# Decoder state kept summed in PSUM with a running bias column; second norm's scale and shift folded into the first MLP weights; context copies given to other engines and banks

### What does this kernel compute?

```python
h = einsum('blv,dv->bld', x, Win) + bin
for each of the 4 layers:
    y = silu(layernorm(h, l1w, l1b))
    y = sconv(y, ...)                      # a complex scan along the 64 positions
    h = h + y * scl
    y = layernorm(h, l2w, l2b)
    y = silu(einsum('bld,fd->blf', y, w1) + b1)
    h = h + einsum('blf,df->bld', y, w2) + b2
y = einsum('blv,dv->blv', layernorm(h, lnl_w, lnl_b), Wout) + bout
x = layernorm(x + y)
x = layernorm(x + autocorrelation_attention(x, ctx, ctx))   # needs three transforms of ctx
x = layernorm(x + mxfp4(x) @ mxfp4(weight).T + bias)
```

### What was edited?

The state is never taken out of PSUM: the input projection writes straight into `XC`, all later sums go on top, and the biases that are not in it are held in a column `base[:, l]` for each layer (the centred input bias plus the second biases of the layers below), which readers add: ScalarE as the bias of its squares, VectorE in one `scalar_tensor_tensor` (add, then multiply). The copy to `H` and the centring matmul from `H` go. The second norm's scale is multiplied into `w1d` once by GpSimd, and its shift is put through the first MLP weights by eight one-column matmuls and added to `b1`; the four layers' weights are loaded at the start and no longer in turn. A fourth bank serves the context transforms, and the copies move: VectorE has four in a slot, ScalarE two, in other places.

```diff
-LANE_BANK = (6, 7, 5)
+LANE_BANK = (6, 7, 5, 4)
...
-        for f, lane in enumerate((0, 1, 1 + t % 2)):
+        for f, lane in enumerate((0, 1 + 2 * (t % 2), 2)):
...
-        w1d = sb("w1d", [P, 2 * F])
+        w1d = sb("w1d", [P, DEPTH * F])
+        base = sb("base", [P, DEPTH + 1])
...
-        HB = [bank(b) for b in (4, 5, 2, 0)]
+        HB = [bank(b) for b in (4, 2, 0, 5)]
...
 # SyncE
-            layer_weights(0)
+            for l in range(DEPTH):
+                layer_weights(l)
...
 # TensorE, slot
                 if first:
                     context_pair(2 * m)
-                    pe.wait_ge(s_h, m + 1)
-                    mm(XC[s], mat(CENTER), H[:, s * N:(s + 1) * N], start=True, stop=False, skip_group_check=True)
                     context_rest(2 * m)
+                if m == 0:
+                    pe.wait_ge(s_base, 1)
+                    for k in range(DEPTH):
+                        pe.wait_ge(s_w1[k], 32)
+                        for j in range(2):
+                            at = 8 + 2 * k + j
+                            last = mm(bank(2)[:, at:at + 1], w1d[0:D, k * F + j * P:k * F + (j + 1) * P],
+                                      raw[0:D, LN2_B * DEPTH + k:LN2_B * DEPTH + k + 1], start=True, stop=True)
+                    last.then_inc(s_b1, 1)
...
 # ScalarE, slot
-                    a(SQ[s], H[:, s * N:(s + 1) * N], ACT.Square).then_inc(s_sq1, 1)
+                a(SQ[s], XC[s], ACT.Square, bias=base[:, m // 2:m // 2 + 1]).then_inc(s_sq1, 1)
...
-                if first:
+                if m == 0:
                     context_copied(act, copy, 2 * m, 0)
+                    context_copied(act, copy, 2 * m, 2)
...
 # GpSimd, once
+            pool.wait_ge(s_b1, 1)
+            for l in range(DEPTH):
+                g_.tensor_scalar(w1d[:, l * F:(l + 1) * F], w1d[:, l * F:(l + 1) * F],
+                                 raw[:, LN2_W * DEPTH + l:LN2_W * DEPTH + l + 1], None, ALU.mult).then_inc(s_w1s, 1)
...
 # VectorE, slot
+                if second:
+                    context_copied(dve, v_.tensor_copy, 2 * m - 2, 1)
...
-                    tt(XN[s], h, RS[s], ALU.mult).then_inc(s_xn1, 1)
+                    stt(XN[s], XC[s], base[:, l:l + 1], RS[s], ALU.add, ALU.mult).then_inc(s_xn1, 1)
...
-                if first:
-                    context_copied(dve, v_.tensor_copy, 2 * m, 1)
                 if second:
+                    context_copied(dve, v_.tensor_copy, 2 * m - 1, 1)
                     dve.wait_ge(s_rs2, m)
-                    do(tt(XN[o], XC[o], RS[o], ALU.mult))
-                    ts(XN[o], XN[o], column(lo, LN2_W), column(lo, LN2_B), ALU.mult, ALU.add).then_inc(s_xn2, 1)
-                if first:
+                    stt(XN[o], XC[o], base[:, lo:lo + 1], RS[o], ALU.add, ALU.mult).then_inc(s_xn2, 1)
+                if first and second:
                     context_copied(dve, v_.tensor_copy, 2 * m, 2)
+                    context_copied(dve, v_.tensor_copy, 2 * m, 0)
...
-                if second and not early:
-                    dve.wait_ge(s_mlp, m)
-                    dve.wait_ge(s_sq1, m + 2)
-                    ts(ho, XC[o], column(lo, B2), None, ALU.add).then_inc(s_h, 1)
-                if first:
-                    context_copied(dve, v_.tensor_copy, 2 * m + 1, 1)
```

More of the change, by code:

```diff
@@ L227, in build @@
                              "s_xlate", "s_wq_in"))
-        s_w1 = [sem(f"s_w1_{k}") for k in range(2)]
+        s_w1 = [sem(f"s_w1_{k}") for k in range(DEPTH)]
         s_cform = [sem(f"s_cform{k}") for k in range(len(LANE_BANK))]
@@ L234, in build @@
         s_dve, s_actc, s_pool = sem("s_dve"), sem("s_actc"), sem("s_pool")
-        (s_zero, s_eps, s_mag, s_tanh, s_winc, s_bc, s_idb, s_winmm, s_h, s_sq1, s_var1, s_rs1, s_xn1, s_silu, s_scan,
+        (s_zero, s_eps, s_mag, s_tanh, s_winc, s_bc, s_idb, s_winmm, s_b1, s_base, s_b1sum, s_w1s, s_sq1, s_var1, s_rs1, s_xn1, s_silu, s_scan,
          s_xc, s_sq2, s_var2, s_rs2, s_xn2, s_w2c, s_hidmm, s_act, s_mlp, s_hn) = (
-            sem(n) for n in ("s_zero", "s_eps", "s_mag", "s_tanh", "s_winc", "s_bc", "s_idb", "s_winmm", "s_h",
-                             "s_sq1", "s_var1", "s_rs1", "s_xn1", "s_silu", "s_scan", "s_xc", "s_sq2", "s_var2",
+            sem(n) for n in ("s_zero", "s_eps", "s_mag", "s_tanh", "s_winc", "s_bc", "s_idb", "s_winmm", "s_b1",
+                             "s_base", "s_b1sum", "s_w1s", "s_sq1", "s_var1", "s_rs1", "s_xn1", "s_silu", "s_scan", "s_xc", "s_sq2", "s_var2",
                              "s_rs2", "s_xn2", "s_w2c", "s_hidmm", "s_act", "s_mlp", "s_hn"))
@@ L303, in layer_weights @@
                 for g in range(2):
-                    sp.dma_start(w1d[g * D:(g + 1) * D, l % 2 * F:(l % 2 + 1) * F],
-                                 w1T[bass.ts(l, D), :]).then_inc(s_w1[l % 2], 16)
-            layer_weights(0)
+                    sp.dma_start(w1d[g * D:(g + 1) * D, l * F:(l + 1) * F],
+                                 w1T[bass.ts(l, D), :]).then_inc(s_w1[l], 16)
+            for l in range(DEPTH):
+                layer_weights(l)
             sp.dma_start(X[:, WROW * N:].rearrange("p (t k) -> p t k", t=VC),
@@ L311, in _ @@
                 sp.dma_start(ctx_ring[:, r * N:(r + 1) * N], pair_rows(ctx_in, r // 2, r % 2)).then_inc(s_ctx[r], 16)
-            layer_weights(1)
             sp.wait_ge(s_zero, 1)
@@ L331, in context_rows @@
                 sp.dma_start(ctx_ring[:, r * N:(r + 1) * N], pair_rows(ctx_in, t // 2, t % 2)).then_inc(s_ctx[r], 16)
[L333 to L341, removed]
+            for t in range(CTX_RING, PAIRS):
                 context_rows(t)
@@ L355, in _ @@
             pe.wait_ge(s_cols, 16)
-            mm(ps[:, 3 * N:3 * N + DEPTH], mat(CENTER), raw[:, B2 * DEPTH:(B2 + 1) * DEPTH], start=True, stop=True)
-            mm(ps[:, 3 * N + DEPTH:3 * N + DEPTH + 1], mat(CENTER), raw[:, BIN:BIN + 1], start=True, stop=True,
+            mm(bank(2)[:, 0:DEPTH], mat(CENTER), raw[:, B2 * DEPTH:(B2 + 1) * DEPTH], start=True, stop=True)
+            mm(bank(2)[:, DEPTH:DEPTH + 1], mat(CENTER), raw[:, BIN:BIN + 1], start=True, stop=True,
                ).then_inc(s_bc, 1)
@@ L367, in _ @@
                     for g in range(2):
-                        last = mm(ps[g * D:(g + 1) * D, cc * N:(cc + 1) * N], win_sb[:, c * D:(c + 1) * D],
-                                  piece(4 * (2 * cc + g) + c), start=(c == 0), stop=(c == VC - 1))
+                        last = mm(XC[cc][g * D:(g + 1) * D, :], win_sb[:, c * D:(c + 1) * D],
+                                  piece(4 * (2 * cc + g) + c), start=(c == 0), stop=(c == VC - 1),
+                                  skip_group_check=True)
                 last.then_inc(s_winmm, 1)
@@ L521, in mixed @@
                         pe.wait_ge(s_idb, 1)
-                        transposes(0, l, bank(4))
+                        transposes(0, l, bank(2))
                     for g in range(2):
@@ L537, in slot @@
                     context_rest(2 * m - 1)
+                    if m == 1:
+                        pe.wait_ge(s_b1sum, 1)
                     pe.wait_ge(s_sq2, m)
@@ L551, in slot @@
                 if second:
-                    pe.wait_ge(s_w1[l % 2], 32 * (l // 2 + 1))
+                    pe.wait_ge(s_w1s, l + 1)
                     pe.wait_ge(s_xn2, m)
@@ L555, in slot @@
                         for g in range(2):
-                            mm(hb[2 * j + g], w1d[g * D:(g + 1) * D, l % 2 * F + j * P:l % 2 * F + (j + 1) * P],
+                            if first and j == 1 and g == 1:
+                                lane, before = LANES[2 * m, 2]
+                                pe.wait_ge(s_fe[lane], before + 1)
+                            mm(hb[2 * j + g], w1d[g * D:(g + 1) * D, l * F + j * P:l * F + (j + 1) * P],
                                XN[o][g * D:(g + 1) * D, :], start=True, stop=True).then_inc(s_hidmm, 1)
                 if first:
+                    if second:
+                        pe.wait_ge(s_act, 4 * m - 3)
                     context_pair(2 * m + 1)
@@ L693, in slot @@
                 if m < 2:
-                    act.wait_ge(s_h, m + 1)
-                    a(SQ[s], H[:, s * N:(s + 1) * N], ACT.Square).then_inc(s_sq1, 1)
+                    act.wait_ge(s_base, 1)
+                    act.wait_ge(s_winmm, m + 1)
                 else:
+                    act.wait_ge(s_base, 2)
                     act.wait_ge(s_mlp, m - 1)
-                    a(SQ[s], XC[s], ACT.Square, bias=column(m // 2 - 1, B2)).then_inc(s_sq1, 1)
+                a(SQ[s], XC[s], ACT.Square, bias=base[:, m // 2:m // 2 + 1]).then_inc(s_sq1, 1)
                 if second:
@@ L705, in slot @@
                     act.wait_ge(s_xc, m)
-                    a(SQ[o], XC[o], ACT.Square).then_inc(s_sq2, 1)
+                    a(SQ[o], XC[o], ACT.Square, bias=base[:, l:l + 1]).then_inc(s_sq2, 1)
                     context_copied(act, copy, 2 * m - 1, 2)
@@ L715, in slot @@
```

(51 more changed lines are left out.)

### Where does the old version spend its time?

The page is one execution under the profiler, slowest core; times in us unless marked ns, Lnnn a source line. Parts: engine busy times, 40 slices in busy tenths (PEclk is TensorE's granted clock), DMA queues, the critical chain, the costliest instruction groups (busy, mean ns, idle before and its releaser), DMA issues.

```text
span 333.3 us, 4495 instructions
## 1 busy us (share of the span) xinstructions
PE 279.0 (84%) x1096; PEld 113.2 (34%) x1096; DVE 274.6 (82%) x875; ACT 240.6 (72%) x562; POOL 178.7 (54%) x225
## 2 busy tenths in 40 slices
PE   1694988888898898798999999999999999778633
PEld 1221233233232332243444454455444344422110
DVE  6978989798888986357899999999999999975530
ACT  6054588897898888885678788888988876574424
POOL 1000414104024021203459998999999999997693
PEclk9999799999999999997999999999999999995855
DMA  6999499610220300700000000000000000000003
GB/s 211 396 329 331 169 170 199 153 31 1 82 62 31 126 0 0 126 2 1 2 0 3 0 2 2 31 25 10 32 34 32 31 33 1 32 31 33 31 32 126
DMA packets 14415, 24.56 MB, mean 74 GB/s; under 512 B 2611, under 2 KB 3251, under 8 KB 14390
## 3 DMA queue, kind: packets, MB, share of 16 engines
q1 hardware_dynamic: 12310, 20.09, 18.1%
q0 software_dynamic: 2080, 4.19, 7.4%
HBM read 15.89 MB, written 4.19 MB: 60 GB/s over the span
## 4 chain that ended last, share of the span: by engine, by line
POOL 33%; PE 21%; DVE 17%; ACT 14%; issue 13%; DMA 1%; POOLq 0%; SPq 0%; DVEq 0%; ACTq 0%
POOL big L869 5%; POOL big L875 4%; ACT big L721 4%; POOL big L862 4%; POOL xq L783 4%; POOL big L853 3%; PE ps L378 3%; POOL X L885 3%; POOL big L778 3%; ACT L722 2%; PE ps L539 2%; POOL big L868 2%; PE ps L556 2%; PE ps L534 2%; PE ps L428 2%
## 5 line engine op out<-in xcount | busy, mean ns | idle before, releaser
L613 ACT ACTIVATE big<-X,lnv 128x512 f32<-128x512 f32 x48 | 34.3, 714 | 12.1 <-DVE X L1055 12.0
L1055 DVE SCALAR_TENSOR_TENSOR X<-ps,X 128x512 f32<-128x512 f32 x48 | 31.2, 683 | 13.7 <-PE ps L510 6.6
L378 PE MATMUL ps<-ctx_ring,consts 64*128 64x512 f32 (+1 forms) x96 | 35.1, 622 | 1.6 <-issue 0.8
L1132 DVE TENSOR_TENSOR big<-ps,ctxf 128x512 f32<-128x512 f32 x48 | 30.4, 681 | 3.1 <-PE ps L456 1.6
L428 PEld LDWEIGHTS ps<-consts,big 96*128 96x128 f32 x256 | 30.7, 192 | 6.6 <-DVE big L1090 2.7
L428 PE MATMUL ps<-consts,big 96*128 96x64 f32 x256 | 30.8, 274 | 1.1 <-DVE big L1090 1.1
L777 POOL TENSOR_TENSOR qs<-ends,qs 128x16 int32<-128x16 int32 x20 | 4.3, 217 | 41.2 <-DVE qs L1031 39.9
L794 POOL TENSOR_TENSOR big<-big 128x512 f32<-128x512 f32 x4 | 5.8, 1444 | 38.4 <-DVE big L1163 27.7
L641 ACT ACTIVATE X<-X,lnv 128x512 f32<-128x512 f32 x32 | 25.9, 808 | 0.6
L1120 DVE MATCH_REPLACE8 big<-w,big 128x64 f32<-128x64 f32 x128 | 25.1, 209 | 0.0
L862 POOL TENSOR_TENSOR big<-big 128x512 f32<-128x512 f32 x16 | 20.3, 1267 | 6.4 <-DVE big L1120 6.0
(11 more groups left out here) (174 smaller groups left out, 701.6 us busy)
## 6 DMA issues: line engine op xcount, KB each, us to landing
big<-in_xT_dram SPq DMA_DIRECT2D x4, 1024.0 KB, 9.3
ctx_ring<-in_ctx_dram SPq DMA_DIRECT2D x16, 256.0 KB, 2.9
out_dram<-X SPq DMA_DIRECT2D x16, 256.0 KB, 2.0
X<-in_x_dram SPq DMA_DIRECT2D x2, 1536.0 KB, 12.9
X<-rows_sb POOLq DMA_DIRECT2D x1, 3072.0 KB, 21.8
X<-in_wq_dram SPq DMA_DIRECT2D x1, 1024.0 KB, 7.6
X<-in_x_dram SPq DMA_DIRECT2D x2, 512.0 KB, 4.0
X<-rows_sb POOLq DMA_DIRECT2D x1, 1024.0 KB, 8.1
```

Source lines behind the costliest of these rows:

```text
L378: mm(bank(LANE_BANK[lane]), mat((CY_0, CY_1, CY_C)[f])[half, :], ctx_ring[half, r * N:(r + 1) * N], start=True, stop=True).then_inc(s_cfor ...
L613: squared[k, n] = chain(a(JUNK[k], row(n), ACT.Square, bias=st[:, 0:1], scale=-float(V), accum_out=st[:, 2:3]))
L1055: stt(row(m), bank(b), 0.0, row(m), ALU.add, ALU.add, accum_out=st[:, 0:1]).then_inc(s_sum[k], 1)
L1132: tt(PW[b], bank(to), ctxf[:, at:at + N], ALU.mult).then_inc(s_pw, 1)
```

### How long did it take before?

| | |
|---|---|
| median of 3 runs | 335.15 us (334.29 to 335.39) |
| the profiled execution | 335.48 us, span 333.3 us |
| mean granted TensorE clock | 0.951 |
| busy | PE 279.0 us (84%), DVE 274.6 us (82%), ACT 240.6 us (72%), POOL 178.7 us (54%) |
| chain that ended last | POOL 33%, PE 21%, DVE 17%, ACT 14%, issue 13% of the span |
| first to last MLP activation of the slots | 42.71 us (slot 1) to 122.90 us (slot 7) |

### What was expected?

The prediction took a loop of waits between engines, with no engine full, to pace the decoder slots. It summed 335.15 - 5.5 (slots) - 3.5 (entry) to about 326 us, range 322.8 to 329.6.

### Did it help?

The kernel now needs 2.7% less time.

The changed kernel took 324.89 us (median of 4 runs, 324.38 to 327.07) against 335.24 us before (median of 4): 10.35 us less. The ratio of the two, as estimated from all these runs, is 0.9731 (95% interval 0.9691 to 0.9771), a gain of 9.0 us (7.7 to 10.4); the medians stand at the upper end of that. The profiled execution took 324.38 us with a span of 322.2 us and is the fastest of its four; the one before took 335.48 us with a span of 333.3 us, more than each of its four. Numbers from the two traces therefore differ by a little more than the medians do.

What follows compares the result with a forecast made beforehand.

Steps and rivals of the forecast that it cites:

- The slots: Decoder slots: period falls to about 12.65 us; seven slots at 0.75 to 0.8 us give about 5.5 us.
- the 13.45 of the first five: Decoder slots before the change: MLP activations return every 13.45 us, taken from slot 1 to slot 6.
- The limit named: Decoder slots: ScalarE's own order holds, with the scan's chain nearly as long; new period about 12.65 us.
- the bound: ScalarE ahead of its MLP activations: free from 54.87 us, they began at 56.18, so at most 1.3 us a slot.
- The entry: Before the first scan: both context copies leave, the scan starts about 3.2 us sooner; 3.5 us in the sum.
- a little earlier: At the entry: the first activation, done at 24.6 us, comes a little earlier still; no separate size given.
- the feared delay by the folded weights: Slot 1: weight landing, one-column matmuls and GpSimd's scaling hold it back over 9 us, giving about 337 us; slower, chance 0.04.
- what follows is a pipeline of its own pace and shifts whole: After the decoder slots: the tile pipeline keeps its pace and only starts earlier, with no gain of its own in the sum.

Runs made afterwards that it cites:

- the fold alone: Kernel before, with only the second norm's scale and shift moved into the first MLP weights and bias; 332.43 us, ratio 0.9908.
- slot copies put back: Changed kernel with the context copies in their old places on VectorE and ScalarE from slot 1 on; 326.78 us, ratio 0.9768.
- fold and slot copies put back: Changed kernel with VectorE's scale-and-shift back and, from slot 1 on, the context copies in their old places; 332.09 us, ratio 0.9894.

### Why was the prediction right, and where its terms were off?

The main cause of the gain (10.35 us by the medians) is that two paths of waits became shorter: 5.01 us in the decoder's slots and 4.30 us at its entry, by the traces. The 5.01 us hang on the fold, that is, on moving the second norm's scale and shift from VectorE into the first MLP weights and bias: with the scale and shift put back on VectorE and everything else as changed, slots 1 to 8 took 94.64 us (88.31 as changed, 93.32 before) and the kernel 332.6 us. At the entry it is two context copies that no longer stand ahead of the first scan: with them put back, the way from the first norm to the scan took 4.37 us (2.01 as changed, 4.96 before) and the kernel 327.35 us.

**The slots** were forecast to go to a period of 12.65 us, worth about 5.5 us. They went to 12.62 us and gave 5.01; the mean before was 13.33 over all seven intervals, a little under the 13.45 of the first five that the sum used. The limit named, ScalarE's own order with the scan's chain nearly as long, is what the trace shows: intervals of 12.78 us that are ScalarE's and of 12.51 us that run through the scan. One reading behind the forecast was loose: ScalarE was called free for the 1.3 us ahead of slot 2's MLP activations, but it copied a context transform there for 0.57 us and waited only 0.82; in slots 3, 5 and 7 it waited 0.28 to 0.29. The change takes that copy away too, so the bound did no harm.

**Which part does it** the prediction left open: it listed the copy, the scale-and-shift, the state copy and the centring matmul, as if each gave its share. They do not add. Over slots 2 to 8 (79.85 us before, 75.86 after) the fold alone saved 2.49 us; fold and summed state, with the copies in their old places, 2.45; fold and copies, with the state copy put back, 1.38; all three 3.99. With the fold in place, then, the summed state added nothing without the moved copies and the moved copies lost 1.11 us without the summed state; only both together brought the last 1.5 us. Without the fold, summed state and moved copies together lost 1.16 us, and the summed state with the fourth bank alone lost 1.69. The fold opens VectorE's path; nearly as long are TensorE's, where the centring matmul sits among the transforms, and ScalarE's, where a copy sat. In the chains of waits each is seen only once the other is gone.

The scale-and-shift takes longer when a GpSimd multiply runs beside it, as in slot 2: 0.55 us alone, 1.09 before and 1.30 with the fold put back. In both it ended 0.28 us after GpSimd's multiply (54.89 against 54.61 us, 52.82 against 52.54), as it would if it had to wait for that.
**The entry** was forecast at 3.5 us, by a scan that starts 3.2 us sooner. The scan started 3.93 us sooner and slot 1 came 4.30 us sooner. Of the 3.93, 2.95 is the shorter way from norm to scan (4.96 to 2.01 us), and putting the copies back undid 2.36 of that; the other 0.59 goes with VectorE's copy of the second half's input into `H` (0.74 us before), which neither kernel has any more. 0.98 is the earlier norm, forecast as "a little earlier", and much of it is luck: in the five other kernels with the same entry up to there the norm started at 22.34 to 23.00 us, about as before (22.63). From the scan to slot 1 the kernel before took 15.10 us and the changed one 14.73. In the one TensorE ran at a granted clock of 0.79 at 32 to 40 us, in the other it waited 1.77 us in slot 1 for VectorE's sum of the folded bias; what each is worth is not separated. That wait is what became of the feared delay by the folded weights: real but small, and not for the weights to land.

**The step that did not hold** is "what follows is a pipeline of its own pace and shifts whole". Up to the seventh residual sum of the tile pipeline it did: 158.00 to 148.69 us, 9.31 us, as at slot 8. The next one came 10.51 us earlier (167.25 to 156.74), the last store 11.1. The next residual sum, before and after:

```profile
167.25 0.68 DVE L1055 SCALAR_TENSOR_TENSOR X<-ps,X 128x512 f32<-128x512 f32 x1
```

```profile
156.74 0.69 DVE L1074 SCALAR_TENSOR_TENSOR X<-ps,X 128x512 f32<-128x512 f32 x1
```

Windows of the kernel before, then of the kernel after at the same stage; the columns behind the busy times are granted clock, DMA share and GB/s:

```profile
150.00:154.00 4.00, 3.23 (x20) 2.12 (x21) 2.91 (x15) 2.73 (x9) 1.50 (x3) 0.97 0.00 0
154.00:158.00 4.00, 3.79 (x10) 1.09 (x6) 3.10 (x18) 1.47 (x6) 1.52 (x2) 0.60 0.01 2
```

```profile
140.00:145.00 5.00, 4.24 (x24) 2.49 (x22) 3.37 (x20) 3.41 (x11) 1.78 (x4) 1.00 0.01 3
145.00:150.00 5.00, 3.86 (x14) 1.32 (x12) 4.10 (x19) 3.40 (x10) 3.02 (x5) 1.00 0.00 0
```

Before, the granted clock fell to 0.60 on average in four microseconds of the pipeline's filling, most of them at the lower of its two levels (1.2 GHz of 2.4): a pair of float32 projection matmuls took 2.02 us there, and 1.13 at the same stage after. After, the clock stayed at 1.00, though TensorE had been about as busy ahead of it (3.23 of 4 us before; 4.24 of 5 after).

The eight traces bear out that this cost most or all of the 10.51 - 9.31 = 1.20 us. From the start of slot 8's MLP activations to that eighth residual sum, four executions with such a fall in the stage (before; entry copies, fold or state copy put back) took 30.96 to 31.24 us. The four whose clock stayed at 1.00 in it (after; slot copies put back; the fold alone; fold and slot copies put back) took 30.04 to 30.25 us. But the change did not clearly remove it: three kernels that differ from the changed one in a single part had the fall too, and with one trace of each it is not shown whether the kernel or the single execution decides. The other 0.6 us came later, most of it in the last tiles, and its cause stays open.

At slot 8 the forecast's 5.5 + 3.5 = 9.0 us stood against 9.31, and this is nearer than the terms were: the slots gave 0.5 us less and the entry 0.8 more. The 9.0 us equal the gain by the estimated ratio (7.7 to 10.4) and lie 1.35 us under the medians' 10.35.

### What carries over to other kernels?

When several engines pass work around a loop, undoing the parts of a change one at a time can overstate them (here 11.4 us for 5.0), and doing one alone says little of the rest; kernels of both kinds were needed here to see which wait stands in front. Look for the instruction that can go from between two engines, here a scale and shift that fits into the next layer's weights, before re-ordering what stands around it. Copies that only have to be done at some time belong behind the instruction that another engine waits for, and each move is worth a look at what then stands ahead of the next such instruction.

### What did the runs show of the hardware?

The granted clock of TensorE differed between kernels at the same stage of the work: 0.60 in the window above in the kernel before and 1.00 after; at 32 to 40 us it was 0.79 before and 1.00 after. With the state copy put back it was 0.68 at 150 to 154 us. Such a fall in the pipeline's filling went with 0.7 to 1.2 us more in that stage. Executions of one kernel differ as well: with the state copy put back, one took 327.24 us at a mean granted clock of 0.965 and another 329.14 us at 0.958.

The start of the first norm varied from 21.65 to 23.00 us among the changed kernel and five others that do the same work up to there; with the fold put back and with the entry copies put back, the trace shows TensorE waiting there for the input transfer. Differences of a microsecond in the total are therefore better read from the marks inside the trace.
